# Two adapter layers over a dense product with one level of Strassen: the first four products interleaved by units of the contraction

**Profile.** One profiled execution on the slowest core, in us unless ns is written; L12 is line 12 of the kernel. 1 busy time (PEld: TensorE's weight loads), 2 busy tenths in 40 slices (PEclk: granted clock), 3 DMA queues, 4 the chain that ended last, 5 costly groups with the idle time before them and its releaser, 6 DMA issues.

```text
span 220.2 us, 3731 instructions; the slowest of 8 cores (214.2 to 220.2 us)
## 1 busy us (share of the span) xinstructions
PE 201.4 (91%) x1491; PEld 191.6 (87%) x1491; DVE 149.7 (68%) x180; ACT 103.1 (47%) x164; POOL 23.8 (11%) x32
## 2 busy tenths in 40 slices
PE   7387999599999999999869999899999799999993
PEld 5277999499898989999869999799999799999993
DVE  1355954789868987879995981993981993982102
ACT  2336834695547845853453542443542453641101
POOL 5004100405200006002002001001001001000000
PEclk9959999969999999999996999999999999999999
DMA  3999999636980078168087395184192292100102
GB/s 22 276 294 280 283 231 358 237 98 190 298 299 29 24 170 275 35 153 279 21 162 249 81 194 204 46 224 188 47 318 92 54 327 74 48 3 24 48 3 71
DMA packets 16897, 34.73 MB, mean 158 GB/s; under 512 B 2000, under 2 KB 10704, under 8 KB 16816
## 3 DMA queue, kind: packets, MB, share of 16 engines
q1 hardware_dynamic: 16672, 33.58, 51.6%
q0 software_dynamic: 208, 0.92, 1.5%
HBM read 30.29 MB, written 4.19 MB: 157 GB/s over the span
## 4 chain that ended last, share of the span: by engine, by line
PE 37%; DMA 26%; DVE 15%; SPq 8%; issue 7%; ACT 3%; POOL 2%; DVEq 0%; ACTq 0%; POOLq 0%
DMA quads<-w_t 16%; PE bank L960 11%; PE bank L964 10%; PE bank L962 10%; DMA w_raw<-w_t 9%; DVE w_ops L649 3%; DVE quads L781 3%; SPq L293 3%; SPq L305 2%; DVE xs L649 2%; PE bank L1010 2%; DVE xa L649 2%; PE bank L973 2%; DVE ops_a L649 1%; PE bank L1020 1%
## 5 line engine op out<-in xcount | busy, mean ns | idle before, releaser
L960 PE MATMUL bank<-xa,w_ops 128*128 128x272 f32 (+1 forms) x152 | 46.8, 308 | 7.5 <-DVE xa L649 4.3
L964 PE MATMUL bank<-xa,w_ops 128*128 128x272 f32 (+1 forms) x152 | 45.9, 302 | 0.0
L962 PE MATMUL bank<-xa,w_ops 128*128 128x272 f32 (+1 forms) x152 | 45.9, 302 | 0.0
L960 PEld LDWEIGHTS bank<-xa,w_ops 128*128 128x128 f32 x152 | 30.8, 203 | 8.9 <-DVE xa L649 4.7
L960 PE MATMUL bank<-xs,w_ops 128*128 128x256 f32 (+1 forms) x120 | 34.6, 289 | 0.0
L964 PE MATMUL bank<-xs,w_ops 128*128 128x256 f32 (+1 forms) x120 | 34.2, 285 | 0.0
L962 PE MATMUL bank<-xs,w_ops 128*128 128x256 f32 (+1 forms) x120 | 34.2, 285 | 0.0
L781 DVE TENSOR_TENSOR quads<-quads 128x1024 f32<-128x1024 f32 x16 | 19.6, 1227 | 18.9 <-POOL quads L954 18.9
L649 DVE TENSOR_TENSOR w_ops<-w_raw,w_ops 128x1024 fp32r<-128x1024 f32 (+1 forms) x22 | 23.7, 1077 | 12.2 <-ACT w_ops L411 10.6
L962 PEld LDWEIGHTS bank<-xa,w_ops 128*128 128x128 f32 x152 | 31.1, 204 | 0.0
L964 PEld LDWEIGHTS bank<-xa,w_ops 128*128 128x128 f32 x152 | 30.9, 203 | 0.0
(11 more groups left out here) (109 smaller groups left out, 423.2 us busy)
## 6 DMA issues: line engine op xcount, KB each, us to landing
quads<-w_t SPq DMA_DIRECT2D x32, 512.0 KB, 8.2
w_raw<-w_t SPq DMA_DIRECT2D x15, 512.0 KB, 7.0
x_raw<-x_t SPq DMA_DIRECT2D x16, 256.0 KB, 8.1
out_t<-stage SPq DMA_DIRECT2D x32, 128.0 KB, 1.9
w_raw<-w_t SPq DMA_DIRECT2D x4, 128.0 KB, 7.5
ids<-ids_in SPq DMA_DIRECT2D x1, 4.5 KB, 1.8
adp<-ba_in,rows POOLq DMA_INDIRECT x1, 8.1
adp<-a_in,rows POOLq DMA_INDIRECT x1, 7.1
```

The lines of the kernel that those rows point to most:

```text
L960: nc.tensor.matmul(bank_[:, at_], op[:, 0, k], x_op[:, k, 0, at_], start=fresh and k == 0, stop=False, skip_group_check=not fresh)
L962: nc.tensor.matmul(bank_[:, at_], op[:, 0, k], x_op[:, k, 1, at_], start=False, stop=False, skip_group_check=not fresh)
L964: return nc.tensor.matmul(bank_[:, at_], op[:, 1, k], x_op[:, k, 0, at_], start=False, stop=stop and k == KQ - 1, skip_group_check=not fresh)
```

**Timings so far.**

- time, median of 3 (lowest to highest): 223.12 us (222.29 to 226.66)
- profiled execution: its time, and span of the slowest core: 222.01 us, 220.2 us
- spans of the 8 cores: 214.2 to 220.2 us
- PE, DVE, ACT busy in the span: 201.4, 149.7, 103.1 us
- matmuls (each with its weight load): 1491
- HBM read, written: 30.29 MB, 4.19 MB
- first matmul of product 0, first matmul of product 1: 11.92 us, 18.87 us
- x11 units in ACT's hands (start of its rounding): 9.22, 10.29, 13.52, 14.59 us
- chunks 1 and 2 of W (start of the diagonal's add): 15.97, 17.62 us
- one rounding of 512 columns on ACT, its rest on DVE: 0.62, 0.69 us

**Reference program.**

```python
# x: (8, 512, 2048) float32; one adapter id of each layer per batch
x = x + (x @ B0[id0].T) @ A0[id0].T                       # rank 16, scaling 1
x = x + x @ W.T + bias + s1[id1] * ((x @ a1[id1].T) @ b1[id1].T)   # W 2048x2048, rank 16
```

**Patch.** The first four products (strips 0 to 3 with x11) are done together: each unit of x11 comes with the same two tiles of four chunks of W, in two transfers of two chunks each, into buffers of their own (laid over xs3, xa22 and xs1, which are written later), and TensorE takes the unit's six matmuls for each of the four banks before the next unit. The warm-up before them is 38 matmuls on zeros, it was 15. The ring of chunks starts with product 4. GpSimd adds the identity to the first four chunks, and it issues the gathers of adapter 1 at other places (the down part after the second unit; the up part without waiting for product 0). Product 7 is done ahead of the turning of c, and product 8 ahead of the cross term. On ACT and DVE the roundings, saves and rests of the early part are reordered, and so are `seed_u3` and `sum_g` of strip 1. In the late part the loads of strip s + 2 stand ahead of the stores of strip s - 1 on the queue; they stood ahead of those of strip s.

```diff
-WARM_UP = 15
+WARM_UP = 38
...
+        first_raw = at("first_raw", xs3_at, [P, FIRST, KQ, P])
+        first_ops = at("first_ops", xa22_at, [P, FIRST, 2, KQ, P], F32R)
...
+        def ring(j):
+
+            return (j - FIRST) % RAW
 
         def early_slot(j):
 
-            return w_ops[:, j % OPS if j < len(EARLY) - 1 else 1]
+            return w_ops[:, ring(j) if j < len(EARLY) - 1 else 0]
...
-            def load_w0(u):
-                sp.dma_start(w_raw[:, 0, 2 * u:2 * u + 2], w_t[early_chunk(0), :, 2 * u:2 * u + 2]
-                             ).then_inc(w0_landed[u], 16)
+            def load_first(u, pair):
+                k = slice(2 * u, 2 * u + 2)
+                at_ = slice(2 * pair, 2 * pair + 2)
+                chunks = w_t[early_chunk(2 * pair):early_chunk(2 * pair + 1) + 1:2 * QUARTERS, :, k]
+                sp.dma_start(first_raw[:, at_, k], chunks.rearrange("s p k c -> p s k c")
+                             ).then_inc(first_landed[u][pair], 16)
...
             for u in range(UNITS):
-                load_w0(u)
                 load_x(0, u)
-            load_raw(1)
-            load_raw(2)
+                load_first(u, 0)
+                load_first(u, 1)
+            load_raw(4)
...
-            for j in range(8, 12):
-                load_raw(j)
+            load_raw(10)
+            load_raw(11)
             sp.wait_ge(product_done, STRIPS)
...
             for s in range(STRIPS):
                 if s + 2 < STRIPS:
                     load_quads(s + 2)
-                store_late(s)
+                if s:
+                    store_late(s - 1)
+            store_late(STRIPS - 1)
...
+            def round_first(u, pair):
+                k = slice(2 * u, 2 * u + 2)
+                at_ = slice(2 * pair, 2 * pair + 2)
+                act.wait_ge(first_landed[u][pair], 16)
+                if u // 2 == pair:
+                    act.wait_ge(first_diagonal_added, u + 1)
+                nc.scalar.copy(first_ops[:, at_, 0, k], first_raw[:, at_, k]).then_inc(first_rounded, 1)
...
             for u in range(UNITS):
-                round_w0(u)
                 round_a11(u)
-                if u == 1:
+                round_first(u, 0)
+                if u == 0:
                     round_A0(0)
-            round_w(1)
-            round_w(2)
+                round_first(u, 1)
+            round_w(4)
             round_down(0)
             round_down(1)
             round_A0(1)
-            save_p1(0)
-            round_w(3)
             round_a12(0)
             round_a12(1)
-            save_p1(1)
-            round_w(4)
+            for s in range(FIRST):
+                save_p1(s)
+            round_w(5)
+            round_up1()
             round_a12(2)
             round_a12(3)
-            save_p1(2)
-            round_w(5)
+            round_w(6)
+            seed_z2()
             act.wait_ge(A0_ready, 1)
             nc.scalar.copy(xs1[:, :, :, H:HX], xa11[:, :, :, H:HX].bitcast(F32)).then_inc(A0_s1_copied, 1)
-            save_p1(3)
-            seed_z2()
-            round_w(6)
             save_p1(4)
             round_w(7)
-            round_up1()
             save_p1(5)
+            round_w(8)
             round_z0(0)
-            round_w(8)
             round_s(S3)
             save_p1(6)
+            round_w(9)
             round_c()
-            round_w(9)
             round_a22(0)
             save_p1(7)
             round_w(10)
+            round_a22(1)
             round_z1(0)
-            round_a22(1)
             round_w(11)
...
+            stage_c11(2)
+            seed_p1(6)
             round_t(0, T2)
             seed_u1(0)
-            stage_c11(2)
-            seed_p1(6)
+            round_g(4)
             round_w(15)
-            round_g(4)
             stage_c11(3)
             seed_p1(7)
+            round_g(5)
             round_t(0, T3)
-            round_g(5)
...
+                if s == 1:
+                    seed_u3(s)
                 if more:
                     round_t(s + 1, B22)
+                if s > 1:
+                    seed_u3(s)
+                if more:
                     round_t(s + 1, T3)
-                seed_u3(s)
-                if more:
                     seed_u1(s + 1)
                     round_t(s + 1, T4)
             round_g(2 * STRIPS - 1)
...
-            def rest_w0(u):
+            def rest_first(u, pair):
                 k = slice(2 * u, 2 * u + 2)
-                dve.wait_ge(w0_rounded, u + 1)
-                rest(w_ops[:, 0, 1, k], w_raw[:, 0, k], w_ops[:, 0, 0, k], w0_ready if u < UNITS - 1 else w_ready)
+                at_ = slice(2 * pair, 2 * pair + 2)
+                dve.wait_ge(first_rounded, 2 * u + pair + 1)
+                rest(first_ops[:, at_, 1, k], first_raw[:, at_, k], first_ops[:, at_, 0, k], first_ready)
...
             for u in range(UNITS):
-                rest_w0(u)
                 rest_a11(u)
-                if u == 1:
+                rest_first(u, 0)
+                if u == 0:
                     rest_A0(0)
-            rest_w(1)
-            rest_w(2)
-            rest_down(0)
-            rest_down(1)
-            rest_A0(1)
+                rest_first(u, 1)
...
+            rest_down(1)
+            rest_A0(1)
             rest_a12(0)
             rest_a12(1)
-            rest_w(4)
+            rest_w(5)
+            rest_up1()
             rest_a12(2)
             rest_a12(3)
-            rest_w(5)
+            rest_w(6)
             sum_s(S3, 0)
-            rest_w(6)
             sum_s(S3, 1)
             rest_w(7)
-            rest_up1()
+            rest_w(8)
             rest_z0(0)
             copy_c()
-            rest_w(8)
             rest_s(S3)
+            rest_w(9)
             rest_c()
-            rest_w(9)
             rest_a22(0)
             sum_s(S2, 0)
             rest_w(10)
+            copy_g(0)
+            rest_a22(1)
             rest_z1(0)
-            rest_a22(1)
-            copy_g(0)
             rest_w(11)
             sum_s(S2, 1)
             copy_g(1)
@@ -868,16 +874,16 @@
             rest_z1(1)
             rest_t(0, T2)
             copy_g(5)
+            rest_g(4)
             rest_w(15)
-            rest_g(4)
             sum_t(0, 2)
             copy_g(6)
+            rest_g(5)
...
+            rest_g(STRIPS)
             sum_t(1, 3)
             sum_t(2, 0)
-            rest_g(STRIPS)
             rest_t(1, T4)
...
+                if s == 1:
+                    sum_g(s)
+                if more:
                     sum_t(s + 1, 3)
-                sum_g(s)
+                if s > 1:
+                    sum_g(s)
...
-            pool.indirect_dma_start(adp[:, 2].rearrange("p k r -> p (k r)"), None, a1_in,
-                                    bass.IndirectOffsetOnAxis(ap=rows[:, 1, 1:2], axis=0)
-                                    ).then_inc(a1_landed, 16)
             pool.wait_ge(ident_ready, 1)
-            for j in range(1, len(EARLY)):
+            for u in range(UNITS):
+
+                at_ = first_raw[:, u, 2 * u]
+                pool.wait_ge(first_landed[u][u // 2], 16)
+                nc.gpsimd.tensor_tensor(at_, at_, ident[:], ALU.add).then_inc(first_diagonal_added, 1)
+                if u == 1:
+                    pool.indirect_dma_start(adp[:, 2].rearrange("p k r -> p (k r)"), None, a1_in,
+                                            bass.IndirectOffsetOnAxis(ap=rows[:, 1, 1:2], axis=0)
+                                            ).then_inc(a1_landed, 16)
+            pool.wait_ge(rows_up1_ready, 1)
+            pool.indirect_dma_start(up_raw[HALF:P], None, up_in,
+                                    bass.IndirectOffsetOnAxis(ap=rows_up1[:, 1:2], axis=0)
+                                    ).then_inc(up1_landed, 16)
+            for j in range(FIRST, len(EARLY)):
...
-                    pool.wait_ge(rows_up1_ready, 1)
-                    pool.wait_ge(product_done, 1)
-                    pool.indirect_dma_start(up_raw[HALF:P], None, up_in,
-                                            bass.IndirectOffsetOnAxis(ap=rows_up1[:, 1:2], axis=0)
-                                            ).then_inc(up1_landed, 16)
             for s in range(STRIPS):
                 for i, tile in (((0, 0), (1, 1)) if 2 * s < KQ else ((2, 1), (3, 0))):
                     at_ = quads[s % 2][:, i, (2 * s + tile) % KQ]
@@ -976,20 +990,20 @@
             def first():
 
                 pe.wait_ge(A0_ready, 1)
-                for k in range(KQ):
-                    if k % 2 == 0:
-                        if k < KQ - 2:
-                            pe.wait_ge(w0_ready, k // 2 + 1)
-                        else:
-                            pe.wait_ge(w_ready, 1)
-                        pe.wait_ge(a11_ready, k // 2 + 1)
-                    last = product_step(early_bank(0), w_ops[:, 0], xa11, k, slice(0, HX), True, True)
-                last.then_inc(product_done, 1)
+                for u in range(UNITS):
```

(112 more changed lines are left out.)

**After the run.** The kernel now needs 3.1% more time.

The kernel takes 229.45 us (median of 9 runs, 228.72 to 230.37) where the kernel before took 222.81 us beside it: a ratio of 1.0312, 95% interval 1.0269 to 1.0354. It is 3.1% slower. The spans of the eight cores went from 214.2 to 220.2 us to 219.9 to 228.0 us; the profiled execution took 229.8 us. In some executions two to six cores are held at a granted clock near 0.80 for most of the span and end about 12 us later; where this matters, the spans of the other cores are compared.

What follows compares the result with a forecast made beforehand. It took TensorE as held by operands until about 20 us, then busy without a break, with DMA queues full at 280 GB/s. 4.5 + 7 - 4 = 7.5 us off 223.1 gave 215.5 us, range 210.5 to 221.

Steps and rivals of the forecast that it cites:

- 768 KB in 2.7 us at 280 GB/s: First four products: 768 KB load in 2.7 us and feed 24 matmuls (2.93 us), ending near 23.5 us, 4.5 us earlier.
- The longer warm-up fills the hole: Start of the kernel: the longer warm-up fills TensorE's idle time from 7.6 us, which should keep the clock up.
- the rival: Start: 38 warm-up matmuls at half clock hold TensorE to 18 us; then about 224 us; no chance of its own given.
- Up to 7 us: Later reordering: removes waits of 2.5 us for gt and 1.9 us for strip 1's copy, plus lower-clock stretches after each.
- 4 us given back to VectorE: Early and later gains: VectorE, full from 110 to 115 us, turns 4 us of them into waits for itself.
- The interleaving is worth 4.5 us: First four products: fed together by units of x and four chunks, they end near 23.5 us, not 28.0 us.

**Why the prediction was wrong.**

The forecast was 215.5 us (210.5 to 221); measured were 229.45 us, 3.1% slower than before.

**Main cause: the loads of the first four chunks are slow because of where their pieces lie in memory.** The changed kernel takes 1 KB out of every 4 KB of four chunks at once, and gets 126 to 175 GB/s from 4 to 20 us, where the kernel before had 262 to 283. With the same bytes, pieces, packets and order, but each 256 KB transfer read from one contiguous place, the rate was 262 to 272 GB/s on all cores and the kernel took 219.4 us in its one execution: 10 us less, from that alone. With the interleaving undone instead, so that three of the chunks came whole, three of four executions took 218.2 to 219.7 us. Splitting the transfers by chunk did nothing (230.0 us). Pieces of 1 KB are not slow as such: x arrives in them too.

What TensorE waits for last at the start is the gather of adapter 0, which the slow loads hold up: it lands 11.8 to 15.5 us after its issue, where it took 7.3 to 8.3 us before and 7.8 to 8.9 us with the contiguous loads. On the slowest core the first product starts at 19.95 us (11.9 before), after 7.4 idle us, and again at half clock.

The Trainium skill, DMA: Bandwidth & Descriptors, section "Latency and other measured facts", lists copies that ran at 103 GB/s with a row pitch of 4 MiB and at 214 GB/s with the same pitch padded by 4 KiB. Here the pieces lie 4 KB apart, in chunks 2 MB apart, and the traces show a fall of similar size, from 262 to 272 down to 126 to 175 GB/s. Whether it is the same effect, no run shows.

**Second cause: the passes over adapter 1's up rows stand ahead of x12's second half** on ScalarE and VectorE. The gather behind them lands 11.7 us after its issue, so that on every core TensorE stood 4.4 to 8.7 us in front of the second half of z (the part of x times adapter 1's down rows that comes from x12). With these passes put back alone the kernel took 225.1 us, 4.3 us less. With both causes taken away, the chunks fed as in the kernel before and the passes put back, it took 212.4 us.

Point by point:

- *768 KB in 2.7 us at 280 GB/s, so that the four products end near 23.5 us, 4.5 us earlier.* This is the step that failed. The 280 GB/s was read from other transfers, of whole chunks; these transfers, in which the chunks lie in 1 KB pieces, ran at 126 to 175, and the four products ended near 35.6 us on the slowest core. The arithmetic behind it was near: with the loads contiguous, the four products ended at 24.0 to 25.1 us.
- *The longer warm-up fills the hole and keeps the clock up.* The 38 matmuls ran at a granted clock of 1.00 and ended at 12.6 us on the slowest core, so the rival, in which they run on at half clock to 18 us, did not come. With the contiguous loads in 1 KB pieces the hole is closed: the granted clock was 1.00 from 4 to 20 us on all cores. With the loads as the changed kernel has them, a second hole opened behind the warm-up. With the interleaving undone and the up rows' passes put back, the closed hole won nothing by the end of the four products (26.1 to 28.7 us, against 26.3 to 29.4 before).
- *Up to 7 us from the waits for gt (a small operand that VectorE writes and TensorE turns) and for the copy in strip 1.* Right in part. The wait of 2.5 us for gt and that of 1.9 us for the copy are gone, and so is the drop of the clock behind the latter. But strip 1, for which the forecast counted 1.9 + 1.6 = 3.5 us, gained 1.9 us in the stretch measured (9.6 us before, 7.7 after), since a wait for another gt took the place of the one for the copy. What I also left out was that the same reordering moved the up rows' passes, whose own wait took the place of the first one for gt.
- *4 us given back to VectorE.* It came, but smaller: the new wait for gt in strip 1 is one for VectorE, 1.4 to 1.6 us on every core, with VectorE busy for 5.00 of the 5 us from 125 to 130 us on the slowest. With both costs taken away by undoing them it stayed (1.1 to 1.7 us), and the kernel still took 212.4 us, some 10 us under the kernel before; its longest single wait was 2.7 us.
- *The interleaving is worth 4.5 us.* Even with fast loads it was not seen in the time. With both costs taken away and the interleaving kept, the kernel took 216.9 us in its one execution (seven cores 209.4 to 212.8, one 215.1); with the interleaving undone it took 212.4 us (four executions, cores 207.9 to 210.8). The four products ended at 24.1 to 25.1 us and not at 26.1 to 28.7, but the DMA queues are full up to 40 us either way, and the head start turns into waits for later chunks, 3.6 us on the slowest core.

So what is good in the change is the rest of it: the longer warm-up, the order of the later work, and the loads of the quads ahead of stores gave together a ratio of 0.958. They were not taken apart; the gain lies behind the four products, since these ended no earlier than before.

**What to carry to other kernels.**

A transfer rate belongs to an access pattern: before feeding work in finer units, measure the rate of exactly these pieces, and if it is low, lay them out contiguously on the host. An operation that waits for a gather belongs behind all work in its engine's program that is ready earlier. And where the DMA queues are full until later than the stage in question, finer feeding can move waits rather than remove them, as it did here in one execution.

**What the runs showed of the hardware.**

- The same number of 1 KB packets moved at 126 to 175 GB/s or at 262 to 272 GB/s from 4 to 20 us, by their addresses in memory alone (the faster rate in one execution, on all eight cores). The 4 KB spacing in a single chunk, for a third of the bytes, is not slow: with chunk 0 alone read so, between transfers of x, the cores moved 273 to 348 GB/s from 6 to 9 us (the kernel before, and the run with the interleaving undone), and 62 to 74 GB/s in the changed kernel. Whether it takes four chunks 2 MB apart at the same offset, or a larger share of such pieces, was not tried.
- A gather issued from GpSimd at 3.0 to 4.0 us landed 11.8 to 15.5 us after its issue beside loads at 126 to 175 GB/s, and 7.2 to 8.9 us after it beside loads at 262 to 285 GB/s.
- In all ten executions of the two kernels with 2 KB pieces, two to six cores, always in the groups 0 and 1, 2 and 3, 4 and 5, 6 and 7, had a mean granted clock of 0.83 to 0.87 (0.80 from 20 to 160 us on the core shown), and spanned 223.8 to 230.3 us beside 213 to 217.5 us for the others. Cores 4 and 5 did so too in one of four executions with the interleaving undone, where no chunk came in 2 KB pieces. The Trainium skill, TensorE: Matmul & The Clock Gate, section "Seeing it yourself", describes a peak-current limiter that takes a whole die to 13/16 of the clock, 0.81. The number agrees; here, though, in each of the ten executions there was a die of which two cores were held and the other two not. The two kernels with 1 KB contiguous pieces did not show it, in one execution each, nor did the fastest kernel (both costs undone, 212.4 us) in four, with all cores at 0.99 to 1.00. What sets it off stays open.
